# A vision tower on one core: patches in two buffers, later loads at the end of layer 0, and distances and values written to DRAM by ACT

## Chip, cores and metric

The kernel is one program on one core of a Trainium2 chip. The metric is the device time of the whole program in microseconds, and lower is better. All arithmetic is in float32.

## What is computed

32 images of 3 x 96 x 96 are cut into 36 patches of 16 x 16, embedded into 256 features and given a class token, so that an image is 37 rows. Two layers of attention and a mixture of 8 experts follow. The change touches only the first stage, "layer 0": the embedding and two attentions. Cut to what matters:

```python
h = tok(x)                                     # patches @ W + b
h = concat([cls_tok, h], axis=1)               # 37 rows per image
h = h + L0_attn(layernorm(h))                  # "rel": scores + rel_q + rel_k, softmax, @ v, @ Wo, layernorm
#   rel_q = einsum('bhld,lrd->bhlr', q, pos_emb)   pos_emb = dist_emb[l - r + M - 1]
#   rel_k = einsum('bhrd,lrd->bhlr', k, pos_emb)
h = h + L0_ffn(layernorm(h))                   # "causal": causal attention, then top-2 experts of 8
h = h + L1_attn(layernorm(h))                  # cosine attention
h = h + L1_ffn(layernorm(h))                   # attention, then top-2 experts with a capacity
```

## The kernel before

**Tiling.** The images go in 11 groups of 3 (`GROUPS`), a group being 111 rows (`TOK`). Each engine runs a hand-written instruction stream; semaphores join them. Layer 0 is a software pipeline of 18 turns (`TURNS0 = GROUPS + 7`). In turn t the engines work on the embedding and the projections of group t, the distances and the scores of rel attention of group t-1, its softmax and output of groups t-2 and t-3, and causal attention of groups t-3 to t-7. `in_work(g)` leaves out groups that don't exist.

**Relative distances.** PE multiplies k (`distances(t, 0)`, at the end of turn t) and q (`distances(t - 1, 1)`, in the next turn) of a group by a table of distances. ACT copies the products out of PSUM into `sb_mid` (L1165, two copies for k, later two for q). They are written to DRAM whole (`distances_out`, L493, to `scratch_k` and `scratch_q`) and read back skewed (`distances_in`, L515, six transfers for each of the two). POOL adds the two (`rel_sum`), DVE adds that to the scores (`scores_in`), and PE's `distances(t, 0)` waits for it.

**Values.** Both attentions send their values through DRAM as well: ACT copies them from PSUM (`values_kept`, L1103, into `sb_y_rows` for rel and `sb_x_T` for causal), `values_out` writes them (L472), and `values_in` reads them back in another layout (L482, two transfers). One semaphore for each attention, `s_v_moved`, counts all three transfers of a group, `V_MOVES = 48`. `values_out` of group n waits until it stands at 48 n, so until the read of group n-1 has landed: the DRAM tensor is then free.

**The order on SP.** In turn t SP issues: the patches of group t (after the embedding of t-1, which frees the only buffer), `distances_out` k, `values_out` rel, `distances_out` q, `distances_in` k and q, `values_in` rel, `values_in` causal of group t-5, `values_out` causal of group t-4. A wait on SP holds up all that stands behind it. The later weights (`late_loads`, nine transfers, 2 MB and more) are issued before turn 2, and the weights of the first two experts (8 transfers, 4 MB) before turn 3.

**The order on ACT.** In turns 3 to 10 it first issues `empty_slots` (L1200), which fills 1.25 MB of DRAM from a constant. Then, besides smaller copies: distances k, queries, exponentials, values rel, distances q, `ctx_T` of causal, `probs_T` of rel, `values_kept` of causal group t-4, then `ctx_T(a1)` (L1154), `probs_T(a2)`, `copy_in(a1)`, exponentials of causal, and `keys_kept(a1)`. PE needs `ctx_T(a1)` before `scores(a1)`, which stands before the transposes, projections and k distances of the turn.

Of the kernel before, what the change touches and what calls it, by code (L numbers as in the profile page):

```python
# [21 lines left out]
IMAGES, PER = 32, 3  # L22
GROUPS = -(-IMAGES // PER)
# [53 lines left out]
def build_tower(nc, A):  # L77
    ctx = ExitStack()
    with ctx:
# [3 lines left out]
        def sem(name):  # L83
            return ctx.enter_context(nc.semaphore(name))
# [180 lines left out]
        patches_flat = x_rows[:].rearrange("p t e -> p (t e)")[:, 0:PK * TOK]  # L265
        patches = patches_flat.rearrange("p (k t) -> p k t", t=TOK)
# [27 lines left out]
        s_patch = sem("s_patch")  # L294
# [35 lines left out]
        for n in ("exp", "chosen", "rank_psum", "position", "slots"):  # L330
# [30 lines left out]
                      (wr1[:], A["wr1"])]  # L361
        N_CONST, N_REST = len(rel_loads), len(causal_loads) + len(late_loads)
# [100 lines left out]
        def _(sp):  # L463
            def load(pairs, done):
                for dst, src in pairs:
                    sp.dma_start(dst, src).then_inc(done, 16)

            def values_out(L, n):

                after(sp, L["s_v_moved"], V_MOVES * n, V_MOVES * GROUPS)  # L470
                sp.wait_ge(L["s_v2"], n + 1)
                sp.dma_start(L["v_dram"][0:PAD, :], L["v2"]).then_inc(L["s_v_moved"], 16)  # L472

# [10 lines left out]
            def patches_in(n):  # L484
                if n > 0:
                    sp.wait_ge(s_tok, n)
                    sp.dma_start(patches_flat, A["xT"][n].rearrange("p k t -> p (k t)")).then_inc(s_patch, 16)

            def distances_out(n, i, way):

                sp.wait_ge(s_qe, 4 * n + (2 if way == "k" else 4))
                after(sp, s_relsum, n)
                sp.dma_start(rel_scratch[way], qe_all[:, i, :]).then_inc(s_qe_out[i], 16)  # L493
# [23 lines left out]
            def first_layer(t):  # L517

                if in_work(t):
                    patches_in(t)  # L520
                if in_work(t - 1):
                    distances_out(t - 1, 1, "k")
                    values_out(a1, t - 1)
                    distances_out(t - 1, 0, "q")
                    distances_in(t - 1, 1, "k")
                    distances_in(t - 1, 0, "q")
                    values_in(a1, t - 1)
                if in_work(t - 5):
                    values_in(a2, t - 5)
                if in_work(t - 4):  # L530
                    values_out(a2, t - 4)

            sp.dma_start(patches_flat, A["xT"][0].rearrange("p k t -> p (k t)")).then_inc(s_patch, 16)
# [3 lines left out]
            first_layer(0)  # L537
            first_layer(1)
            load(late_loads, s_rest)
            first_layer(2)  # L540
            load_expert(sp, m0, 0, 0, s_weights[0])
            load_expert(sp, m0, 1, 1, s_weights[1])
            for t in range(3, TURNS0):
                first_layer(t)
# [58 lines left out]
        def _(pe):  # L603
# [99 lines left out]
            def embed(n):  # L703

                pe.wait_ge(s_patch, 16 * (n + 1))
                for k in range(PK):
                    last = nc.tensor.matmul(tokens_psum, patches[:, k, :], wtok[:, k, :],  # L707
                                            start=(k == 0), stop=(k == PK - 1))
                last.then_inc(s_tok, 1)
# [127 lines left out]
            pe.wait_ge(s_patch, 16)  # L837
            hold_clock(bank[6], 8, wtok[:, 0:2, :].rearrange("p k e -> p (k e)"))
            pe.wait_ge(s_const, 16 * N_CONST)
            for t in range(TURNS0):  # L840
                if t == 3:
                    pe.wait_ge(s_rest, 16 * N_REST)
                first_layer(t)
            rank(m0)
# [227 lines left out]
        def _(act):  # L1072
# [32 lines left out]

            def own_rows(L):

                blocks = L["qM"][:].rearrange("p c j (i k) -> p c (j i) k", k=SEQ)
                return blocks[:, :, 0:PER * PER:PER + 1, :]
# [95 lines left out]
            def first_layer(t):  # L1205
                if in_work(t - 3) and t - 3 < EXPERTS:
                    empty_slots(t - 3)
                if in_work(t - 1):
                    distances(t - 1, (0, 1))
                    queries_kept(a1, t - 1, "a_bq")  # L1210
                if in_work(t - 2):
                    exps(a1, t - 2)
                if in_work(t - 1):
                    values_kept(a1, t - 1)
                if in_work(t - 4):
                    keys_kept(a2, t - 4, "f_bk")
                if in_work(t - 7):
                    normed_T(t - 7, router0_psum)
                if in_work(t - 1):
                    distances(t - 1, (2, 3))  # L1220
                if in_work(t - 7):
                    rows_kept(a2, t - 7, t - 7)
# [8 lines left out]
                if in_work(t - 4):  # L1231
                    values_kept(a2, t - 4)
                if in_work(t - 2):
                    ctx_T(a1, t - 2, "a_bv")
# [144 lines left out]
        def _(dve):  # L1379
# [379 lines left out]
            for t in range(TURNS0 - 1):  # L1759
                if t == 3:  # L1760
                    dve.wait_ge(s_rest, 16 * N_REST)
                    carry_dve()
                first_layer(t)

# [628 lines left out]
```

## Time and profile before

| | us |
|---|---|
| median of 3 runs | 997.42 |
| the runs | 990.1, 997.42, 998.17 |
| the profiled execution, its time | 1000.75 |
| the profiled execution, its span | 999.1 |
| PE busy in the span | 792.3 |
| DVE busy | 444.5 |
| ACT busy | 333.3 |
| POOL busy | 235.6 |

The span runs from the first to the last instruction of one execution. Busy time counts no waits and no issuing of DMAs. Layer 0 takes about the first 345 us of the span, and the experts and layer 1 the rest. Between the groups of rows below, "turn n" is the turn in which PE embeds group n.

### The profile page before, as it was taken

The page shows a single profiled execution, that of the slowest core. Times are in us where ns is not written, and L with a number is a line of the kernel's source. Part 1 is how long each engine was busy: PE and PEld are TensorE (multiplying, and loading weights), DVE is VectorE, ACT ScalarE, POOL GpSimd, SP SyncE. Part 2 cuts the span into 40 slices and gives each one's busy share as a digit, 9 for nine tenths or more (in the row PEclk, how much of TensorE's full clock was granted, in tenths as well). Part 3 has the DMA queues.
Part 4 walks back from the last instruction along what each step waited for, and adds up shares of the span by engine and source line. Part 5 has one row for each costly group of instructions (what it writes and reads, how often), then busy time and mean ns, then how long its engine had stood idle before and what let it go on. Part 6 is the DMA issues. An engine that isn't in the chain of part 4 may idle for free.

```text
span 999.1 us, 18568 instructions
## 1 busy us (share of the span) xinstructions
PE 792.3 (79%) x6680; PEld 620.7 (62%) x6681; DVE 444.5 (44%) x1166; ACT 333.3 (33%) x753; POOL 235.6 (24%) x368
## 2 busy tenths in 40 slices
PE   5676779797886745989989696999999976799940
PEld 3564667585675415768868564777778763377730
DVE  3233767585966420101101113688788754211135
ACT  0323445464643101222233321465555530011101
POOL 2112223241411070000000012243342213400064
PEclk9767999898977676999989997899999988799985
DMA  6776776766511431241061630000000001235422
GB/s 218 203 252 198 206 192 178 182 170 186 131 36 40 138 92 33 88 157 42 21 221 42 220 122 23 10 20 9 14 14 6 2 1 41 75 99 192 151 91 76
DMA packets 84760, 104.73 MB, mean 105 GB/s; under 512 B 54392, under 2 KB 66280, under 8 KB 81908
## 3 DMA queue, kind: packets, MB, share of 16 engines
q1 hardware_dynamic: 79012, 77.33, 26.0%
q0 software_dynamic: 5376, 12.87, 4.1%
q10 hardware_dynamic: 304, 13.63, 3.9%
q8 instruction: 43, 0.70, 0.3%
q14 instruction: 25, 0.20, 0.1%
HBM read 75.16 MB, written 43.50 MB: 119 GB/s over the span
## 4 chain that ended last, share of the span: by engine, by line
PE 50%; DMA 12%; DVE 11%; issue 11%; SPq 5%; POOL 5%; ACT 4%; DVEq 1%; POOLq 0%; ACTq 0%
PE banks L873 7%; PE banks L861 6%; PE banks L625 5%; DMA sb_x_rows<-in_xT 4%; PE banks L913 4%; PE banks L921 4%; PE banks L707 3%; DMA scratch_k<-sb_mid 3%; PE banks L959 3%; POOL XS_dram L2098 2%; PE banks L699 2%; SPq L515 2%; PE banks L668 2%; PE banks L984 2%; PE banks L654 2%
## 5 line engine op out<-in xcount | busy, mean ns | idle before, releaser
L873 PE MATMUL banks<-sb_x_T,sb_w_up 128*128 128x256 f32 (+1 forms) x448 | 101.2, 362 | 15.1 <-issue 15.1
L1266 ACT ACTIVATE sb_mid<-banks,sb_b_up 128x256 f32<-128x256 f32 x112 | 52.8, 474 | 159.1 <-PE banks L873 159.1
L873 PEld LDWEIGHTS banks<-sb_x_T,sb_w_up 128*128 128x128 f32 x448 | 81.3, 201 | 28.9 <-issue 18.6
L861 PE MATMUL banks<-sb_w_dn,sb_mid 128*128 128x256 f32 x368 | 96.4, 382 | 0.0
L1849 DVE TENSOR_SCALAR sb_x_T<-banks,sb_cols 128x256 f32<-128x256 f32 x30 | 14.9, 537 | 176.7 <-issue 150.1
L861 PEld LDWEIGHTS banks<-sb_w_dn,sb_mid 128*128 128x128 f32 x368 | 67.3, 193 | 7.5
L707 PE MATMUL banks<-sb_wtok,sb_x_rows 128*111 128x256 f32 x132 | 45.7, 517 | 25.1 <-DMA sb_x_rows<-in_xT 20.7
L609 PE MATMUL banks<-sb_mats 128*128 128x512 f32 (+1 forms) x134 | 60.2, 594 | 0.0
L2122 POOL DMA_DIRECT2D XS_dram<-sb_y_rows x14 | 10.1, 718 | 201.5 <-DVE sb_y_rows L1863 201.5
L707 PEld LDWEIGHTS banks<-sb_wtok,sb_x_rows 128*111 128x111 f32 x132 | 31.3, 246 | 36.9 <-issue 21.2
L625 PE MATMUL banks<-sb_causal_xT,sb_mats 128*128 128x111 f32 x352 | 49.2, 299 | 5.8 <-ACT sb_causal_xT L1076 4.9
L625 PEld LDWEIGHTS banks<-sb_causal_xT,sb_mats 128*128 128x128 f32 x352 | 47.4, 213 | 9.5 <-ACT sb_causal_xT L1076 7.3
L2098 POOL DMA_INDIRECT XS_dram<-sb_SRC,sb_slot x44 | 42.0, 955 | 41.2 <-issue 41.2
L913 PE MATMUL banks<-sb_x_T,sb_w_up 128*128 128x384 f32 x128 | 44.8, 505 | 1.2 <-DVE sb_x_T L1876 1.2
L1276 ACT ACTIVATE sb_mid<-banks 128x384 f32<-128x384 f32 x32 | 15.7, 491 | 86.7 <-PE banks L913 86.7
L921 PE MATMUL banks<-sb_w_dn,sb_mid 128*128 128x256 f32 x192 | 43.9, 379 | 0.0
L609 PEld LDWEIGHTS banks<-sb_mats 128*128 128x128 f32 x134 | 26.8, 203 | 27.0 <-issue 25.9
L1876 DVE COPY sb_x_T<-banks 128x768 f32<-128x768 f32 x8 | 7.7, 957 | 75.8 <-PE banks L901 75.8
L921 PEld LDWEIGHTS banks<-sb_w_dn,sb_mid 128*128 128x128 f32 x192 | 35.9, 190 | 6.3
L913 PEld LDWEIGHTS banks<-sb_x_T,sb_w_up 128*128 128x128 f32 x128 | 25.3, 199 | 17.8 <-issue 3.4
L1165 ACT ACTIVATE sb_mid<-banks 111x584 f32<-111x584 f32 x44 | 26.5, 654 | 27.4 <-PE banks L722 27.4
L1146 ACT ACTIVATE sb_causal_pT<-banks 96x444 f32<-96x444 f32 x44 | 21.2, 532 | 41.2 <-PE banks L678 41.2
(296 smaller groups left out, 1611.1 us busy)
## 6 DMA issues: line engine op xcount, KB each, us to landing
sb_w_up<-in_e_w SPq DMA_DIRECT2D x8, 1024.0 KB, 5.4
sb_w_dn<-in_e_w SPq DMA_DIRECT2D x8, 1024.0 KB, 7.7
scratch_k<-sb_mid SPq DMA_DIRECT2D x11, 511.0 KB, 5.3
scratch_q<-sb_mid SPq DMA_DIRECT2D x11, 511.0 KB, 5.3
sb_w_up<-in_g_w SPq DMA_DIRECT2D x8, 512.0 KB, 4.3
sb_w_dn<-in_g_w SPq DMA_DIRECT2D x8, 512.0 KB, 5.1
sb_x_rows<-XS_dram SPq DMA_DIRECT2D x15, 256.0 KB, 2.8
sb_x_rows<-in_xT SPq DMA_DIRECT2D x11, 333.0 KB, 4.3
```

Of the source, the lines that this page charges most:

```text
L609: nc.tensor.matmul(free[:, 0:wide_], dense[:, 0:128], dense[:, 0:wide_], start=True, stop=True)
L625: last = nc.tensor.matmul(dst[:, m * TOK:(m + 1) * TOK], mat(f"{p}_W{w}", c, m * 128, (m + 1) * 128), L["xT"][:, c, :], start=(c == 0), st ...
L707: last = nc.tensor.matmul(tokens_psum, patches[:, k, :], wtok[:, k, :], start=(k == 0), stop=(k == PK - 1))
L861: return nc.tensor.matmul(bank[5 + t][:, 0:E], mid[:, f, t * TILE:(t + 1) * TILE], w_dn[b][:, f * E:(f + 1) * E], start=(f == 0), stop=(f ...
L873: last = nc.tensor.matmul(bank[f % RING][:, 0:n * TILE], w_up[b][:, at:at + 128], x_T[:, c, 0:n * TILE], start=(c == 0), stop=(c == CT - 1))
L913: last = nc.tensor.matmul(bank[f % RING][:, 0:CHUNK], w_up[b][:, at:at + 128], x_T[:, c, :], start=(c == 0), stop=(c == CT - 1))
L921: last = nc.tensor.matmul(bank[6 + t // 2][:, t % 2 * E:(t % 2 + 1) * E], mid[:, f, t * TILE:(t + 1) * TILE], w_dn[b][:, f * E:(f + 1) * E ...
L959: last = nc.tensor.matmul(dst, ln["xT"][:, c, :], mat(f"l_W{w}", c), start=(c == 0), stop=(c == CT - 1))
L1146: last = nc.scalar.activation(L["pT"][:, 4 * i:4 * i + 4, :].rearrange("p t q -> p (t q)"), L["pT_psum"][i][0:CK, 0:4 * TOK], ACT.Copy)
L1165: nc.scalar.activation(qe[:, i, :].rearrange("p (r t g h) -> p t g r h", t=HALVES, g=2, h=DIST)[:, pair], banks8[0:TOK, at:at + 2, 0:REL * ...
L1266: nc.scalar.activation(mids[0][:, f, :], bank[f % RING][:, 0:STEP], ACT.Gelu, bias=b_up[b][:, f:f + 1])\
L2098: pool.indirect_dma_start(out=M["XS"], out_offset=bass.IndirectOffsetOnAxis(ap=slot[:, at:at + 1], axis=0), in_=SRC_pad[:, g * E:(g + 1) * ...
```

## The change

- The patches get a second buffer, in the half of `kb_flat` that layer 0 doesn't use, and a semaphore each. SP issues the patches of group t+1 at the head of turn t, and waits only for the embedding of t-1.
- `distances_out` and `values_out` go from SP's stream to ACT's, each directly behind the copy that makes its data, with the same waits.
- `late_loads` go to the head of turn 11 and the experts' first weights to the head of turn 12. PE and DVE wait for the late loads at the end of layer 0 instead of in turn 3.

```diff
-        patches_flat = x_rows[:].rearrange("p t e -> p (t e)")[:, 0:PK * TOK]
+        patches_flat = [x_rows[:].rearrange("p t e -> p (t e)")[:, 0:PK * TOK], kb_flat[:, PER * E:PER * E + PK * TOK]]
+        LATE = GROUPS
...
             def patches_in(n):
-                if n > 0:
-                    sp.wait_ge(s_tok, n)
-                    sp.dma_start(patches_flat, A["xT"][n].rearrange("p k t -> p (k t)")).then_inc(s_patch, 16)
+                if n > 1:
+                    sp.wait_ge(s_tok, n - 1)
+                sp.dma_start(patches_flat[n % 2], A["xT"][n].rearrange("p k t -> p (k t)")).then_inc(s_patch[n % 2], 16)
...
             def first_layer(t):                                   (SP)
-                if in_work(t):
-                    patches_in(t)
+                if in_work(t + 1):
+                    patches_in(t + 1)
                 if in_work(t - 1):
-                    distances_out(t - 1, 1, "k")
-                    values_out(a1, t - 1)
-                    distances_out(t - 1, 0, "q")
                     distances_in(t - 1, 1, "k")
                     distances_in(t - 1, 0, "q")
                     values_in(a1, t - 1)
                 if in_work(t - 5):
                     values_in(a2, t - 5)
-                if in_work(t - 4):
-                    values_out(a2, t - 4)
...
+            for t in range(TURNS0):
+                if t == LATE:
+                    sp.wait_ge(s_rest, 16 * len(causal_loads))
+                    load(late_loads, s_rest)
+                if t == LATE + 1:
+                    load_expert(sp, m0, 0, 0, s_weights[0])
+                    load_expert(sp, m0, 1, 1, s_weights[1])
                 first_layer(t)
...
+            def values_out(L, n):                                 (ACT)
+                after(act, L["s_v_moved"], V_MOVES * n, V_MOVES * GROUPS)
+                act.wait_ge(L["s_v2"], n + 1)
+                act.dma_start(L["v_dram"][0:PAD, :], L["v2"]).then_inc(L["s_v_moved"], 16)
+
+            def distances_out(n, i, way):                         (ACT)
+                act.wait_ge(s_qe, 4 * n + (2 if way == "k" else 4))
+                after(act, s_relsum, n)
+                act.dma_start(rel_scratch[way], qe_all[:, i, :]).then_inc(s_qe_out[i], 16)
...
                     distances(t - 1, (0, 1))
+                    distances_out(t - 1, 1, "k")
                     queries_kept(a1, t - 1, "a_bq")
...
                     values_kept(a1, t - 1)
+                    values_out(a1, t - 1)
...
                     distances(t - 1, (2, 3))
+                    distances_out(t - 1, 0, "q")
...
                     values_kept(a2, t - 4)
+                    values_out(a2, t - 4)
                 if in_work(t - 2):
                     ctx_T(a1, t - 2, "a_bv")
```

## Rows read from the trace of the kernel before

**Rows 1.** Waits of PE, 0 to 480 us: total us, times, longest us.

```profile
PE banks L707 <- DMA sb_x_rows<-in_xT: 20.7, 4, 8.1
```

**Rows 2.** Waits of SP, 100 to 265 us.

```profile
SPq L472 <- DMA sb_causal_vB<-values_causal: 24.2, 6, 8.5
```

**Rows 3.** Timeline of SP's issues, turn 7: start us, us, then what.

```profile
164.18 0.32 SPq L493 DMA_DIRECT2D scratch_k<-sb_mid  x1
166.05 4.71 SPq L472 DMA_DIRECT2D values_rel<-sb_y_rows  x1
...
173.30 3.42 SPq L515 DMA_DIRECT2D sb_mid<-scratch_k  x6
176.85 2.42 SPq L515 DMA_DIRECT2D sb_mid<-scratch_q  x6
179.37 0.97 SPq L482 DMA_DIRECT2D sb_rel_vB<-values_rel  x2
180.44 0.86 SPq L482 DMA_DIRECT2D sb_causal_vB<-values_causal  x2
183.78 0.31 SPq L472 DMA_DIRECT2D values_causal<-sb_x_T  x1
```

**Rows 4.** Timeline of ACT, turn 7; in brackets the idle time before and its releaser.

```profile
161.37 0.75 ACTq L1200 DMA_DIRECT2D XS_dram<-in_c_spare  x1
...
162.95 1.21 ACT L1165 ACTIVATE sb_mid<-banks 111x584 f32<-111x584 f32 x2 [0.99 <-PE banks L722]
...
172.85 0.38 ACT L1103 ACTIVATE sb_x_T<-banks 111x256 f32<-111x256 f32 x1
174.86 0.60 ACT L1154 ACTIVATE sb_rel_cT<-banks,sb_cols 128x111 f32<-128x111 f32 x2 [1.63 <-PE banks L690]
```

**Rows 5.** SP's timeline, turns 5 and 11: write of distances k, write of causal values.

```profile
120.52 0.38 SPq L493 DMA_DIRECT2D scratch_k<-sb_mid  x1
...
137.84 0.31 SPq L472 DMA_DIRECT2D values_causal<-sb_x_T  x1
...
259.31 0.31 SPq L493 DMA_DIRECT2D scratch_k<-sb_mid  x1
...
275.29 0.31 SPq L472 DMA_DIRECT2D values_causal<-sb_x_T  x1
```

**Rows 6.** Timeline of ACT: the copies of distances k in turns 5 and 11.

```profile
117.62 1.21 ACT L1165 ACTIVATE sb_mid<-banks 111x584 f32<-111x584 f32 x2 [4.21 <-PE banks L722]
...
258.08 1.21 ACT L1165 ACTIVATE sb_mid<-banks 111x584 f32<-111x584 f32 x2 [0.99 <-PE banks L722]
```

**Rows 7.** Timeline of ACT, turns 2 and 3: ctx_T of rel, then the next k copies.

```profile
59.48 0.60 ACT L1154 ACTIVATE sb_rel_cT<-banks,sb_cols 128x111 f32<-128x111 f32 x2 [0.82 <-PE banks L690]
...
70.41 1.21 ACT L1165 ACTIVATE sb_mid<-banks 111x584 f32<-111x584 f32 x2 [2.36 <-PE banks L722]
...
90.40 0.60 ACT L1154 ACTIVATE sb_rel_cT<-banks,sb_cols 128x111 f32<-128x111 f32 x2 [0.82 <-PE banks L690]
...
96.90 1.21 ACT L1165 ACTIVATE sb_mid<-banks 111x584 f32<-111x584 f32 x2 [0.99 <-PE banks L722]
```

**Rows 8.** Busy time by stretch: start:end, length, busy us (instructions) of PE, PEld, DVE, ACT, POOL, granted clock as a fraction, DMA share, GB/s.

```profile
59.50:71.60 12.10, 10.81 (x90) 8.66 (x90) 3.60 (x8) 2.72 (x8) 2.76 (x3) 0.58 0.82 288
90.40:98.10 7.70, 7.00 (x96) 5.79 (x97) 4.65 (x8) 3.53 (x10) 4.26 (x5) 1.00 0.55 170
194.50:199.90 5.40, 5.39 (x14) 3.89 (x14) 0.00 (x0) 0.00 (x0) 0.00 (x0) 0.50 0.59 62
```

**Rows 9.** Timeline of SP, turn 3: the patches, behind the expert weights.

```profile
65.42 0.44 SPq L487 DMA_DIRECT2D sb_x_rows<-in_xT  x1
```

**Rows 10.** Timeline of PE: the embeddings of turns 3 and 8.

```profile
82.83 4.99 PE L707 MATMUL banks<-sb_wtok,sb_x_rows 128*111 128x256 f32 x12 [8.09 <-DMA sb_x_rows<-in_xT]
...
194.51 5.43 PE L707 MATMUL banks<-sb_wtok,sb_x_rows 128*111 128x256 f32 x12 [5.02 <-DMA sb_x_rows<-in_xT]
```

**Rows 11.** The tile scratch_k: its write, from issue to landing, 11 of them.

```profile
DMA to landing us min/median/max: 3.3/5.3/12.3
```

More of the change, by code:

```diff
@@ L263, in build_tower @@
         picked2 = kb_flat[0:TOK, 0:2 * GROUPS * EXPERTS].rearrange("p (k g e) -> p k g e", k=2, e=EXPERTS)
-        patches_flat = x_rows[:].rearrange("p t e -> p (t e)")[:, 0:PK * TOK]
-        patches = patches_flat.rearrange("p (k t) -> p k t", t=TOK)
+        patches_flat = [x_rows[:].rearrange("p t e -> p (t e)")[:, 0:PK * TOK], kb_flat[:, PER * E:PER * E + PK * TOK]]
+        patches = [p.rearrange("p (k t) -> p k t", t=TOK) for p in patches_flat]
         qe_all = mid_flat[0:PAD, 0:2 * REL * HEADS].rearrange("p (i r) -> p i r", i=2)
@@ L293, in build_tower @@
         s_rest = sem("s_rest")
-        s_patch = sem("s_patch")
+        s_patch = [sem(f"s_patch{i}") for i in range(2)]
         s_tok = sem("s_tok")
@@ L466, in load @@
                     sp.dma_start(dst, src).then_inc(done, 16)
[L468 to L472, printed above, removed]
             def values_in(L, n):
@@ L484, in patches_in @@
             def patches_in(n):
-                if n > 0:
-                    sp.wait_ge(s_tok, n)
-                    sp.dma_start(patches_flat, A["xT"][n].rearrange("p k t -> p (k t)")).then_inc(s_patch, 16)
[L489 to L493, printed above, removed]
+                if n > 1:
+                    sp.wait_ge(s_tok, n - 1)
+                sp.dma_start(patches_flat[n % 2], A["xT"][n].rearrange("p k t -> p (k t)")).then_inc(s_patch[n % 2], 16)
             def distances_in(n, i, way):
@@ L529, in first_layer @@
                     values_in(a2, t - 5)
-                if in_work(t - 4):
-                    values_out(a2, t - 4)
-            sp.dma_start(patches_flat, A["xT"][0].rearrange("p k t -> p (k t)")).then_inc(s_patch, 16)
+            patches_in(0)
             load(embed_loads, s_wtok)
@@ L536, in _ @@
             load(causal_loads, s_rest)
[L537 to L543, printed above, removed]
+            for t in range(TURNS0):
[5 more added lines that the diff above has]
+                    load_expert(sp, m0, 1, 1, s_weights[1])
                 first_layer(t)
@@ L703, in embed @@
             def embed(n):
-                pe.wait_ge(s_patch, 16 * (n + 1))
+                pe.wait_ge(s_patch[n % 2], 16 * (n // 2 + 1))
                 for k in range(PK):
-                    last = nc.tensor.matmul(tokens_psum, patches[:, k, :], wtok[:, k, :],
+                    last = nc.tensor.matmul(tokens_psum, patches[n % 2][:, k, :], wtok[:, k, :],
                                             start=(k == 0), stop=(k == PK - 1))
@@ L836, in _ @@
             pe.wait_ge(s_wtok, 16)
-            pe.wait_ge(s_patch, 16)
+            pe.wait_ge(s_patch[0], 16)
             hold_clock(bank[6], 8, wtok[:, 0:2, :].rearrange("p k e -> p (k e)"))
@@ L840, in _ @@
             for t in range(TURNS0):
-                if t == 3:
-                    pe.wait_ge(s_rest, 16 * N_REST)
+                if t == 4:
+                    pe.wait_ge(s_rest, 16 * len(causal_loads))
                 first_layer(t)
+            pe.wait_ge(s_rest, 16 * N_REST)
             rank(m0)
@@ L1104, in values_kept, with values_out, distances_out @@
                     .then_inc(L["s_v2"], 1)
+            def values_out(L, n):
+                after(act, L["s_v_moved"], V_MOVES * n, V_MOVES * GROUPS)
+                act.wait_ge(L["s_v2"], n + 1)
+                act.dma_start(L["v_dram"][0:PAD, :], L["v2"]).then_inc(L["s_v_moved"], 16)
+            def distances_out(n, i, way):
+                act.wait_ge(s_qe, 4 * n + (2 if way == "k" else 4))
+                after(act, s_relsum, n)
+                act.dma_start(rel_scratch[way], qe_all[:, i, :]).then_inc(s_qe_out[i], 16)
             def own_rows(L):
@@ L1759, in _ @@
             for t in range(TURNS0 - 1):
-                if t == 3:
-                    dve.wait_ge(s_rest, 16 * N_REST)
+                if t == 4:
+                    dve.wait_ge(s_rest, 16 * len(causal_loads))
                     carry_dve()
                 first_layer(t)
+            dve.wait_ge(s_rest, 16 * N_REST)
+            carry_dve()
             def entries(link_, k):
```

## The prediction

> **What bounds the kernel now.** I read first PE's waits, since PE is the busiest engine: in layer 0 its longest wait for a transfer that the change touches is for patches, 20.7 us in four turns (3, 6, 8 and 10), up to 8.1 at a time [rows 1]. Next the order on SP, because the patches were issued late, not moved slowly: SP reaches them only behind the write of the causal values, and that write stands waiting until the read-back of the group before has landed, 24.2 us in six turns [rows 2]. The reader should see in SP's turn 7 one unbroken chain [rows 3]: write of distances k, its landing, six reads of k, six of q, two reads of rel values, two of causal values, their landing, and only then the write of the next causal values, the step that ends a turn on SP. Then ACT in the same turn [rows 4]: its copy of those causal values starts at 172.85 and is done at 173.2, 10.6 us before SP is let through at 183.78. ACT loses nothing by that today; it goes on with ctx_T of rel at 174.86. So layer 0 holds two loops of nearly equal length, the one of PE and ACT and the one of SP, tied loosely. From the k copies of turn 5 (done at 117.62 + 1.21 = 118.8) to those of turn 11 (259.3) six turns take 140.5 us, 23.4 each [rows 6].
>
> **The change part by part.**
>
> *Patches early.* The second buffer lets them be issued a turn ahead. The four waits can go, 20.7 us as a ceiling [rows 1], and PE's matmuls after such a pause get faster: the 12 of turn 8 took 5.43 us [rows 10] at a granted clock of 0.50 of 2.4 GHz, its lower level of 1.2 [rows 8]. Three of the four waits lie in turns 5 to 11 and are already part of the 23.4 us a turn; I count them there. Turn 3 is by itself (below).
>
> *Later weights.* Today the patches are issued behind the expert weights, at 65.42, and reach PE at 82.83, after 8.09 us of idle [rows 9, 10]. With the loads gone turn 3 starts up to 8.1 us sooner. What is late next is the read-back of the distances: k leaves ACT at 70.41 + 1.21 = 71.6 [rows 7] and needs about the 17.3 us of turn 5 [rows 5] before all is back and summed, so to 89; the k copies of the next turn, now done at 98.1 [rows 7], can't be done much before 92.5. I take 5.5 us, ends 3 and 8. In turn 11 and 12 the loads run beside work that has no patches to wait for; the reads of causal values queue behind 4 MB there. Beside the 17.4 us from 65.42 to 82.83 that the same weights cost the patches [rows 9, 10], the reads of turn 12 are issued about 13 us after the weights; I take 0, end +3.
>
> *Writes on ACT.* Two of the four waits that move are harmless: the distances wait for ACT's own copy and for a sum that PE's order has already required; the rel values wait for a read-back of the turn before. The fourth is not. The write of causal values of group t-4 waits for the read-back of group t-5, and SP issues that read-back in the same turn t, behind both distance reads, which themselves need the k and q writes of that turn. The wait that SP serves today moves to ACT. Queued behind it there are ctx_T of rel, the transposed probabilities of causal, the copy of the next group's rows, the causal exponentials and the keys; PE's rel scores wait for the first, and its projections and next k distances for the rest. The wait first applies in turn 5 (group 1).
>
> The new loop, from one k copy to the next:
> - k write issued to causal write let through: 17.3 us in turn 5, 16.0 in turn 11 [rows 5], 19.6 in turn 7 [rows 3]; four further turns lie at 16.8, 17.3, 19.3 and 25.5. The k write lands before the reads start, 9.1 us in turn 7 (164.18 to 173.30), with the 1.25 MB fill issued 2.8 us before it [rows 3, 4]. In the changed kernel that fill is always just ahead, now in the same queue, but the patches are not. I take 18.5, between turn 5 and turn 7; ends 16.0 and 19.6.
> - Write issued and ACT restarted: 0.5 (0.3 is a write's issue [rows 3]); ends 0.3 and 0.8.
> - ctx_T of rel to the end of the next k copies: 7.7 us in turn 3 at full clock (90.40 to 98.1), 12.1 in turn 2 (59.48 to 71.6) at 0.58 [rows 7, 8]. PE will come out of a pause: after distances q it has some 8 us of work and then nothing until ACT is through, about 6 us. After the 5.02 us pause of turn 8 the clock stood at 0.50 for 5.4 us [rows 8, 10]. I take 9.5, ends 7.7 and 12.1.
>
> That is 28.5 us against 23.4, +5.1 in each of six turns, +30.6. With all low ends it is 24.0, with all high ends 32.5, so +4 to +55. Turn 11 has the stall too: ACT is let through 16.0 us after the k write against ctx_T's 10.7 after the k copy in turn 7 (164.16 to 174.86), 5.3 and the issue, of which PE's own wait for the distances covers some; +4, ends 0 and 6. In turns 12 to 14 no distances are left and the wait is short: 0.
>
> *ACT's own issuing.* In turns 1 to 4, before the stall, two to four writes of 0.3 to 0.4 us a turn, each behind a drained copy, lie on ACT's way to the next q copy: +3, ends 0 and 5. In later turns the stall covers them.
>
> A rule of the skill bears on the gain of a second issuing engine. The rows show that SP's issue of the rel values took 4.71 us, 4.7 us behind ACT's fill [rows 3, 4]. The Trainium skill, "DMA: Bandwidth & Descriptors", section "Issuing engines are not separate DMA queues", says that issuing from several engines only saves the sequencer's issue time. By that rule the writes land no sooner on ACT's queue, and the sum stays as it is; had they landed in a separate lane, the first term would fall by some 4 us a turn. The row agrees, as far as the two queues visibly disturb each other.
>
> **The sum.** +30.6 + 4 - 5.5 + 3 = +32.1 us. On the profiled execution's 1000.75 that is 1032.9; the median of the runs stands 3.3 lower, so 997.4 + 32.1 = 1029.5.
>
> **The rivals.**
>
> *The loop closes in time (faster).* If the freed SP brings the read-back sooner, because k is written at once and lands in 4.3 us (between the least, 3.3, and the median, 5.3 [rows 11]), the first term is 4.3 + 3.4 + 2.4 + 1.0 + 3.3 = 14.4 (reads as in turn 7 [rows 3], last term 180.44 to 183.78). With 0.3 and 7.7 the turn is 22.4: six turns give -6, turn 3 gives -8, the issuing +2, together -12, so 985. The point from which it decides is a new loop of 23.4 us. For it: in turns 6, 8 and 10 SP is late with the k write today, so the measured turns hold some slack. Against it: the fill ahead of k (9.1 us in turn 7), and a stall of 6 us or more between ACT's copy and SP's release in every one of turns 5 to 11. Chance 0.10. Between it and the forecast, within 1% (about what a measurement of this kernel can tell from no change), a loop of about 23.5 to 25: 0.12.
>
> *ACT is also held in issuing (still slower).* The second write that ACT issues after its own fill may be held like SP's 4.71 us [rows 3], in each of turns 4 to 10; that puts the q copies, and with them the q reads, some 4 us later, of which 1 to 2 us come behind the k reads; with the lower clock for the whole of ctx_T to k copies (12.1) the turn is 32.5. That gives +55 and 1050. Chance 0.18. The Trainium skill, "Perfetto Trace Analysis", section "DMA Instruction — HWDGE (DVE, Sync)", has the descriptor generator locked by one sequencer at a time and the lock wait inside the profiled issue; by that ACT's writes would wait for SP's, which is this rival.
>
> *The change doesn't do what it says.* The patches could still be late if SP reached the head of a turn late. But they are then issued about 13 us or more ahead of their use, and 333 KB landed from turn 3's full queue in 17.4 us at the very worst. Chance 0.03, inside the slower cases.
>
> **How the numbers follow.** Forecast (1010 to 1045) 0.57, held in issuing 0.18 with the patches' case beside it 0.03, within 1% 0.12, faster 0.10. The range leaves out the faster case and the top of the slow one: 1004 to 1050. Faster by over 1%: 0.10; within 1%: 0.12; slower by over 1%: 0.78.
>
> **What would show it.** PE's waits for patches gone. On ACT, in turns 5 to 11, an idle time of 8 us or more between the causal value copy and ctx_T of rel, released by the read-back of causal values. k copies 28 us apart instead of 23.4. Turn 3's embedding near 76. PE idle before rel scores, lower clock behind it. The prediction is wrong if the distances are back within 15 us of the k write, or if ACT's pause turns out to lie in time that PE spends on other work.

## The result, and the profile after

The changed kernel takes 1033.98 us, the median of four runs (1025.43, 1031.61, 1036.35, 1036.68). Beside it the kernel before takes 993.76 (988.66, 990.1, 997.42, 998.17; three of these gave the 997.42 from which the forecast was worked). The ratio is 1.0392, with a 95% interval of 1.0301 to 1.0482: slower by 4%, inside the forecast range and 4.5 us above the forecast of 1029.5. Here and below a ratio compares only the faster executions of each kernel, so it can differ a little from the ratio of the two medians. The profiled execution took 1036.35 with a span of 1034.7, against 1000.75 and 999.1.

The longest wait of PE, 0 to 480 us (total us, times, longest us). It answers to [rows 1]:

```profile
PE banks L638 <- issue: 43.7, 7, 7.7
```

The wait for patches is gone, all 20.7 us of it. In its place PE stands idle seven times ahead of the rel scores (L638), 43.7 us in all. "Issue" means that the profile found no releaser for this wait; ACT's side names it. The longest wait of ACT, 100 to 330 us:

```profile
ACT sb_rel_cT L1151 <- DMA sb_causal_vB<-values_causal: 59.2, 7, 9.7
```

The wait that SP had, 24.2 us in six turns [rows 2], is now ACT's, and it is longer: 59.2 us in the seven turns 5 to 11. The line names ctx_T, because issuing a write isn't counted as work. What ACT stood at was the write of the causal values ahead of it. ACT's timeline in turn 7 shows it, against [rows 4]:

```profile
171.72 1.20 ACT L1162 ACTIVATE sb_mid<-banks 111x584 f32<-111x584 f32 x2 [1.85 <-PE banks L706]
172.95 0.32 ACTq L1101 DMA_DIRECT2D scratch_k<-sb_mid  x1
...
182.04 0.38 ACT L1088 ACTIVATE sb_x_T<-banks 111x256 f32<-111x256 f32 x1
191.07 0.31 ACTq L1095 DMA_DIRECT2D values_causal<-sb_x_T  x1
191.42 0.60 ACT L1151 ACTIVATE sb_rel_cT<-banks,sb_cols 128x111 f32<-128x111 f32 x2 [9.00 <-DMA sb_causal_vB<-values_causal]
...
202.19 1.20 ACT L1162 ACTIVATE sb_mid<-banks 111x584 f32<-111x584 f32 x2 [2.08 <-PE banks L706]
```

The values are copied by 182.4, and their write goes out at 191.07. SP's timeline of the same turn, against [rows 3], shows what lies between:

```profile
180.80 3.31 SPq L504 DMA_DIRECT2D sb_mid<-scratch_k  x6
184.21 2.10 SPq L504 DMA_DIRECT2D sb_mid<-scratch_q  x6
186.41 0.80 SPq L477 DMA_DIRECT2D sb_rel_vB<-values_rel  x2
187.30 0.86 SPq L477 DMA_DIRECT2D sb_causal_vB<-values_causal  x2
188.21 0.43 SPq L482 DMA_DIRECT2D sb_kb_flat<-in_xT  x1
```

From the k write at 172.95 it is 7.85 us to the first read of k, 7.4 to the end of SP's issues of causal reads at 188.16, and 2.9 to their landing at 191.07: 18.1 us. The patches, behind it all, are nonetheless a turn early. PE in that pause and behind it:

```profile
184.22 0.94 PE L662 MATMUL banks<-sb_ident,sb_causal_pr 111*96 111x111 f32 x8
192.12 2.53 PE L638 MATMUL banks<-sb_rel_kB,sb_rel_qM 32*111 32x74 f32 x48 [6.97 <-issue]
...
195.75 3.72 PE L609 MATMUL banks<-sb_rel_xT,sb_mats 128*128 128x111 f32 x16 [0.17 <-ACT sb_rel_xT L1061]
```

The same busy times by stretch, with the columns of [rows 8], for the pause and for the way from ctx_T to the k copies:

```profile
184.20:192.10 7.90, 0.94 (x8) 0.74 (x9) 5.09 (x10) 0.68 (x3) 4.54 (x6) 0.74 0.74 169
192.10:202.20 10.10, 9.91 (x89) 8.41 (x90) 3.10 (x6) 3.60 (x9) 0.00 (x0) 0.53 0.23 82
```

PE works 0.94 of 7.9 us, and then 10 us at a granted clock of 0.53, close to its lower level of 1.2 GHz. Where the clock is full the same 48 scores take 1.41 us, and the same 16 projections 2.01.

The k copies on ACT's timeline in turns 4, 5 and 11 answer to [rows 6, 7]:

```profile
90.90 1.20 ACT L1162 ACTIVATE sb_mid<-banks 111x584 f32<-111x584 f32 x2 [0.99 <-PE banks L706]
...
112.04 1.21 ACT L1162 ACTIVATE sb_mid<-banks 111x584 f32<-111x584 f32 x2 [4.59 <-PE banks L706]
...
291.10 1.20 ACT L1162 ACTIVATE sb_mid<-banks 111x584 f32<-111x584 f32 x2 [1.93 <-PE banks L706]
```

From turn 5 (done at 113.25) to turn 11 (292.30) six turns take 179.05 us, 29.84 each against 23.4. That accounts for all: turn 5 is 5.6 us early (118.83 before), six turns add 179.05 - 140.46 = 38.6, and turn 11 adds 2.3 up to the first step behind layer 0, the matmuls that rank the tokens (340.07 before, 375.35 after): -5.6 + 38.6 + 2.3 = +35.3, and the span grew by 35.6. The late loads (277 to 282 us) and the expert weights (306 to 311 us) have no price that stands out, but none of a few us is ruled out either: from the k copies of turn 11 to the ranking it is 80.8, 76.6 and 76.9 us in three executions without them and without ACT's wait, and 79.3 in the kernel before with only the loads moved.

**A measure for what follows.** The kernel from the ranking on isn't touched, yet its length varies from one execution to the next: 659.0 us before, 659.4 after, and 649.7 to 662.9 in the runs below. So each experiment is read by its median against the kernel before on the same chip, and by the distance of its k copies from turn 5 to turn 11, "a turn".

### The profile page after: what moved, and what is told of

The parts are those of the page before. It is cut to its first block, busy times and chain, and to the rows that moved or that the text cites. A ratio compares the mean times of both kernels' runs of the same rounds, so it can differ in the third digit from the quotient of the medians.

```text
span 1034.7 us, 18570 instructions
## 1 busy us (share of the span) xinstructions
PE 809.3 (78%) x6680; PEld 637.2 (62%) x6681; DVE 447.6 (43%) x1167; ACT 334.4 (32%) x753; POOL 234.6 (23%) x368
## 4 chain that ended last, share of the span: by engine, by line
PE 56%; issue 15%; DVE 10%; ACT 6%; POOL 5%; DMA 5%; SPq 2%; DVEq 1%; ACTq 1%; POOLq 0%
PE banks L609 7%; PE banks L858 7%; PE banks L846 6%; PE banks L898 4%; PE banks L906 4%; PE banks L638 3%; PE banks L691 3%; PE banks L944 3%; PE banks L683 2%; POOL XS_dram L2101 2%; PE banks L652 2%; PE banks L617 2%; PE banks L969 2%; PE banks L662 1%; PE banks L952 1%
## 5 line engine op out<-in xcount | busy, mean ns | idle before, releaser
L858 PEld LDWEIGHTS banks<-sb_x_T,sb_w_up 128*128 128x128 f32 x448 | 81.8, 202 | 28.9 <-issue 18.5
L638 PE MATMUL banks<-sb_rel_kB,sb_rel_qM 32*111 32x74 f32 x528 | 24.4, 356 | 45.8 <-issue 43.7
L638 PEld LDWEIGHTS banks<-sb_rel_kB,sb_rel_qM 32*111 32x111 f32 x528 | 22.6, 266 | 47.9 <-issue 45.5
L609 PE MATMUL banks<-sb_rel_xT,sb_mats 128*128 128x111 f32 x176 | 37.6, 401 | 3.9 <-ACT sb_rel_xT L1061 3.7
L609 PEld LDWEIGHTS banks<-sb_rel_xT,sb_mats 128*128 128x128 f32 x176 | 35.1, 305 | 7.0 <-ACT sb_rel_xT L1061 4.1
```

Source lines behind the costliest of these rows:

```text
L609: last = nc.tensor.matmul(dst[:, m * TOK:(m + 1) * TOK], mat(f"{p}_W{w}", c, m * 128, (m + 1) * 128), L["xT"][:, c, :], start=(c == 0), st ...
L638: last = nc.tensor.matmul(dst, L["qM"][rows_, c, j, :], L["kB32"][rows_, c, j * SEQ:(j + 1) * SEQ, :], start=(j == 0 and c == 0), stop=(j ...
L858: last = nc.tensor.matmul(bank[f % RING][:, 0:n * TILE], w_up[b][:, at:at + 128], x_T[:, c, 0:n * TILE], start=(c == 0), stop=(c == CT - 1))
```

## The experiments

The theory: the write of causal values waits for the read-back of the group before, and on ACT this wait closes a loop, k copies, k write, reads, causal reads, causal write, ctx_T, scores, projections, k copies, that is longer than the turn was. The rivals: ACT is held in issuing; the write belongs on SP but other parts of the change cost too; or the low clock, not the wait, is what costs.

### One part undone, and each part alone

**Only the causal write back on SP.** Everything else stays as changed.

```diff
             def first_layer(t):                                   (SP)
...
                 if in_work(t - 5):
                     values_in(a2, t - 5)
+                if in_work(t - 4):
+                    values_out(a2, t - 4)
...
                     values_kept(a2, t - 4)                        (ACT)
-                    values_out(a2, t - 4)
```

> The changed kernel with one write put back: the causal values' write to DRAM is issued by SP again, after the causal read-back of the same turn; patches, late loads, the distance writes and the rel values' write stay as changed. If ACT's wait for the causal read-back is the whole cost, the pause ahead of ctx_T of rel goes, k copies lie 21 to 22.5 us apart instead of 29.8, and the time falls below the kernel before: 980 us (970 to 990). If ACT's own issuing of writes or the new queue behind the fill costs the time, k copies stay over 25 us apart and the time over 1010 us.

Measured: 978.08 us against 990.45, ratio 0.9873 (0.9821 to 0.9925). The k copies are 20.96 us apart. One moved write carries more than the whole loss; the rest of the change is worth 1.3%.

**Only the causal write moved to ACT**, in the kernel before: the same two lines the other way round.

> The kernel before with one write moved: the causal values' write goes from SP to ACT, behind its copy. Patches, loads and the other writes stay on SP as before. If this wait on ACT is the cost, k copies lie 28 to 31 us apart in turns 5 to 11 and the time is 1035 us (1025 to 1048), as slow as the whole change or slower. If the cost comes from the sum of the moves, the time stays under 1010 us.

Measured: 1037.56 us, ratio 1.0561 (1.0453 to 1.067), k copies 29.3 us apart. The waits of ACT (100 to 330 us) and of PE (0 to 480) are those of the changed kernel, by its own line numbers:

```profile
ACT sb_rel_cT L1158 <- DMA sb_causal_vB<-values_causal: 62.8, 7, 9.8
```

```profile
PE banks L652 <- issue: 45.4, 7, 7.8
```

Undoing and doing agree: this one write is the cause. The other parts give back what lies between 1.056 and 1.039, though these two intervals touch.

**Only the second patch buffer**, in the kernel before: `patches_flat` and `s_patch` as in the change's diff, and on SP

```diff
-                if in_work(t):
-                    patches_in(t)
+                if in_work(t + 1):
+                    patches_in(t + 1)
```

> The kernel before with the patches in two buffers, issued a turn ahead, and nothing else changed. If PE's waits for patches were real time, the turns 5 to 11 fall from 23.4 to about 22 us, and turn 3 gains little since the distances still land behind the expert weights: 985 us (978 to 992). If the read-back of the distances stands right behind the patches, the time is that of the kernel before within 5 us.

Measured: 987.52 us, ratio 1.0007 (0.9947 to 1.0068): no gain that can be measured. The waits of PE (0 to 480 us) say where it may have gone:

```profile
PE banks L722 <- DVE sb_rel_sc L1448: 20.5, 8, 11.0
```

PE no longer waits for patches. But its wait ahead of the k distances, for the scores to which the summed distances are added, went from 6.5 us (three times, before) to 20.5: two thirds of the 20.7 us came back there. Most of that is a single wait, in turn 4:

```profile
97.02 1.33 PE L722 MATMUL banks<-sb_relk,sb_rel_kT 32*111 32x146 f32 x16 [11.02 <-DVE sb_rel_sc L1448]
```

The expert weights are still issued before turn 3 here, and the k write behind them (66.91) lands only by 81.97. So the 8.09 us that PE lost ahead of turn 3's embedding are lost ahead of the k distances of turn 4 instead, and the k copies start at 98.42, no earlier than before (96.90). In turns 5 to 11 it is otherwise. The waits for distances are 9.5 us where they were 6.5, the 12.6 us of waits for patches are gone, and the k copies lie 21.15 apart instead of 23.4. That gain of 13 us is in the trace and not in the median. The profiled execution was the fastest of ten (974.43), and some 9 us of that lie behind the ranking (649.7 against 659.0), where nothing was changed; what differs between executions stays open.

**Only the later loads**, in the kernel before: the two `if t == LATE` blocks and the waits as in the change's diff.

> The kernel before with the late loads at the head of turn 11 and the expert weights at the head of turn 12, and nothing else changed. Theory: turn 3 loses its 8.1 us wait for patches and the turns after it are as before: 5 to 8 us faster, about 987 us. Rival: the 4 MB delay the causal values' reads in turn 12, which cost what turn 3 gives: within 3 us of the kernel before.

Measured: 985.73 us, ratio 0.9998 (0.9954 to 1.0042). The k copies of turn 4 start at 93.26 instead of 96.90 [rows 7], and those of turn 5 at 113.89 instead of 117.62: 3.7 us come forward, which is under what the median resolves. But by turn 11 they lie 12.3 us ahead (245.78 against 258.08), 21.98 apart, and the stretch behind the ranking happened to be the longest of all in this execution (662.9 us), which hides part of that in its total. So medians and traces disagree: by the medians neither the buffer nor the loads bring a gain alone, while together, with three writes on ACT, they bring 1.3%; by the one trace of each, a turn falls from 23.4 to 21.15 and 21.98 alone and to 20.96 together. The traces say that the gains overlap; how large each is in the median isn't shown.

### Is it the wait, or the clock behind it?

**The kernel before once more**, unchanged, to see how typical its first trace was.

> The kernel before, once more, for a second profile. Its spread in single runs is 978 to 1000 us. If the first profile (1000.75) is typical of layer 0, turn 11's k copy starts near 258 us and patches cost PE some 20 us in four waits. If the three patch waits of turns 6, 8 and 10 come and go from run to run, turn 11's k copy starts near 246 to 250 us, and little is left for the second patch buffer to win.

Measured: 987.73 us in a single run, k copies from 114.19 (turn 5) to 254.20 (turn 11), 23.3 apart. Turn 11 lies between the two expectations, but its lead on the first trace is there in turn 5 already (114.19 against 117.62). So the 23.4 stands, and so do the waits for patches:

```profile
PE banks L707 <- DMA sb_x_rows<-in_xT: 25.0, 6, 11.3
```

**PE kept busy in the pause.** The changed kernel with seven filler matmuls of 128x512 ahead of the rel scores (the 14 counts halves, and the profile records 14). They write to a PSUM bank that isn't in use.

```diff
                 if in_work(t - 1):
+                    if 5 <= t <= GROUPS:
+                        hold_clock(bank[6], 14)
                     after(pe, a2["s_added"], t - 3)
                     after(pe, a1["s_cT"], t - 1)
                     scores(a1, t - 1)
```

> The changed kernel with seven 128x512 matmuls into a free bank put before the rel scores in turns 5 to 11, some 6 us of work that falls into PE's pause; the wait on ACT stays. If the lower clock behind the pause makes ctx_T to k copies 11.6 us long instead of 7.7, that stretch falls to 8 to 9 us, k copies lie 26 to 27 us apart instead of 29.8, and the time is 15 to 20 us shorter than the changed kernel's, about 1015 us. If the stretch is long for another reason, the time stays at 1030 us or above.

Measured: 1019.81 us against 995.16, ratio 1.0253 (1.0204 to 1.0301), k copies 27.44 apart instead of 29.84. ACT's wait stays (64.1 us, seven times). PE's timeline in turns 6 and 8:

```profile
144.21 6.19 PE L593 MATMUL banks<-sb_mats 128*128 128x512 f32 x14
151.85 1.41 PE L638 MATMUL banks<-sb_rel_kB,sb_rel_qM 32*111 32x74 f32 x48 [1.45 <-issue]
...
154.22 3.72 PE L609 MATMUL banks<-sb_rel_xT,sb_mats 128*128 128x111 f32 x16 [0.17 <-ACT sb_rel_xT L1063]
...
208.00 1.41 PE L638 MATMUL banks<-sb_rel_kB,sb_rel_qM 32*111 32x74 f32 x48 [1.53 <-issue]
...
210.28 2.01 PE L609 MATMUL banks<-sb_rel_xT,sb_mats 128*128 128x111 f32 x16 [0.35 <-ACT sb_rel_xT L1063]
```

In turn 6 the scores are back at 1.41 us, from 2.53, but the projections still take 3.72, and from ctx_T (151.15) to the end of the k copies (161.90) it is 10.75 us. In turn 8, and likewise in turns 5, 7 and 9, the projections are at 2.01 too, the granted clock is full, and the same stretch takes 7.8 us. The mean of the six turns is 8.8, against 11.6 in the changed kernel, inside the 8 to 9 expected; the distance of the k copies, 27.44, is a little over the 26 to 27 expected, since the clock fell in two turns. In the four in which it held they lie 26.13 apart on average, and 29.55 in the same turns of the changed kernel. So the clock is over half of the price there, 3.4 us, and the pause itself the 2.7 that remain above 23.4. Both hang on the wait: without it, below, a turn takes 20.0 us.

### Where the wait costs nothing, and without it

**The write at the end of ACT's turn**, still on ACT, still with its wait:

```diff
                     values_kept(a2, t - 4)
-                    values_out(a2, t - 4)
...
                     keys_kept(a1, t, "a_bk")
+                if in_work(t - 4):
+                    values_out(a2, t - 4)
```

> The changed kernel, with ACT's write of the causal values moved from directly behind their copy to the end of ACT's turn, behind the keys of rel. The wait stays on ACT, and the write goes on being issued by ACT; only what is queued behind it changes: no longer ctx_T, the transposes' copies, the copy of the next rows and the keys, but only the next k copies. Theory: the cost is what stood behind the wait, not the wait or the engine. The read of causal values lands about 18.2 us after the k write, and ACT reaches the end of its turn about 16.7 us after it where nothing holds it up; the next k copies come at 19.3. So the wait is 1.5 us long and costs 0 to 1 us a turn: k copies 20 to 22 us apart, 975 to 987 us, PE's idle before the rel scores gone. Rival: any wait for the read-back on ACT starts a loop that keeps its length (18 us of loop and what follows it): k copies 25 or more apart, 1000 us or more.

Measured: 978.96 us against 991.41, ratio 0.9899 (0.9852 to 0.9945), k copies 21.77 apart. ACT's timeline:

```profile
169.51 0.60 ACT L1111 ACTIVATE sb_rel_kT<-banks,sb_cols 128x111 f32<-128x111 f32 x2 [0.42 <-PE banks L609]
172.94 0.31 ACTq L1095 DMA_DIRECT2D values_causal<-sb_x_T  x1
173.29 0.76 ACTq L1197 DMA_DIRECT2D XS_dram<-in_c_spare  x1
174.15 1.20 ACT L1162 ACTIVATE sb_mid<-banks 111x584 f32<-111x584 f32 x2 [4.05 <-issue]
```

The same write, the same wait and the same engine, with less behind it: the kernel goes from 1.039 to 0.990 of the time before. ACT still stands from 170.1 to 172.94, and the k copies come 1.8 us a turn later than in the version below, which has no such wait. So it isn't quite free, since the k copies are queued behind it.

**Two DRAM tensors for the causal values**, in the changed kernel. The reads count on their own semaphore, the writes on two others, and the write of group n waits for the read-back of group n-2.

```diff
+        a2["v_drams"] = [a2["v_dram"],
+                         nc.dram_tensor("values_causal1", [V_ROWS, HPC * E], F32, kind="Internal").ap()]
+        a2["s_v_wrote"] = [sem(f"causal_v_wrote{i}") for i in range(2)]
...
             def values_out(L, n):                                 (ACT)
+                if L is a2:
+                    after(act, L["s_v_moved"], 32 * (n - 1), 32 * GROUPS)
+                    act.wait_ge(L["s_v2"], n + 1)
+                    act.dma_start(L["v_drams"][n % 2][0:PAD, :], L["v2"]).then_inc(L["s_v_wrote"][n % 2], 16)
+                    return
```

> The changed kernel with all four writes on ACT, but two DRAM tensors for the causal values in turn, and semaphores of their own for writes and reads, so that the write of a group waits only for the reads of the group before the last. Nothing else is changed. If the wait on ACT, and not the write on ACT, is the cost, ACT's pause ahead of ctx_T of rel goes, k copies lie 20.5 to 22 us apart, and the time is 977 us (968 to 987), like that of the first experiment. If ACT's writes themselves hold up the turn, the time is over 1010 us.

Measured: 968.96 us against 995.16, ratio 0.9758 (0.9714 to 0.9801), k copies 19.98 apart. This is the fastest version by its median, faster than both kernels. ACT's timeline in one turn, and below it rows of the chain that ended last over the same turn (start us, us, what), show what limits it now:

```profile
156.70 0.31 ACTq L1107 DMA_DIRECT2D values_causal<-sb_x_T  x1
157.29 0.60 ACT L1167 ACTIVATE sb_rel_cT<-banks,sb_cols 128x111 f32<-128x111 f32 x2 [0.68 <-PE banks L681]
...
166.42 1.20 ACT L1178 ACTIVATE sb_mid<-banks 111x584 f32<-111x584 f32 x2 [2.22 <-PE banks L713]
```

```profile
147.15 8.22 DMA scratch_k<-sb_mid
155.39 0.30 SPq L511
...
161.05 0.31 SPq L511
161.40 1.76 DMA sb_mid<-scratch_q
163.16 0.07 issue
163.23 1.44 POOL sb_mid L2084
164.69 0.85 DVE sb_rel_sc L1465 x2
165.54 0.04 issue
165.59 0.81 PE banks L713 x16
166.44 0.53 issue
166.97 0.66 ACT sb_mid L1178
167.65 8.15 DMA scratch_k<-sb_mid
```

The causal write goes out 0.1 us behind its copy, and ctx_T is released by PE. The chain is now the distances' own round: 8.2 us for k to land, 6.0 for SP's twelve reads, 1.8 for the last to land, and POOL's sum, DVE's, PE's next k distances and ACT's copy of them, 20.5 us from one k write to the next.

### What each of the other parts is worth, once the wait is gone

**One patch buffer again**, with two DRAM tensors.

```diff
-                if in_work(t + 1):
-                    patches_in(t + 1)
+                if t > 0 and in_work(t):
+                    patches_in(t)
```

> The version with two DRAM tensors for the causal values, but with one buffer for the patches: they are issued at the head of the turn that uses them, after the embedding of the group before, as in the kernel before. Theory: the patches were late in the kernel before only because SP stood waiting to write the causal values. With that gone SP comes to the head of a turn some 9 us before PE's embedding (the last read of causal values is issued at 163.6, the embedding starts at 172.2 in the version with both buffers), and the patches need about 7. PE waits for patches under 5 us in all of turns 5 to 11, the k copies stay 20 to 20.8 us apart, and the time is 968 to 977. Rival: the second buffer is worth having by itself: PE waits for patches 2 us or more in each turn, the k copies are 22 or more apart and the time is 980 or above.

Measured: 976.27 us against 991.41, ratio 0.9899 (0.978 to 1.0018), k copies 21.2 apart. Neither theory is met cleanly. PE waits for patches in two turns, 5.9 us in all, once much longer than I had allowed for. PE's and SP's timelines around it:

```profile
219.65 5.05 PE L698 MATMUL banks<-sb_wtok,sb_x_rows 128*111 128x256 f32 x12 [3.78 <-DMA sb_x_rows<-in_xT]
```

```profile
207.87 0.43 SPq L489 DMA_DIRECT2D sb_x_rows<-in_xT  x1
```

The patches were issued 11.8 us ahead, 0.7 us behind ACT's fill (207.21), and still came late. The embedding then took 5.05 instead of 2.84 us. The second buffer is cover for such a turn. Whether it is worth something in the median these runs don't settle. The version with both buffers and nothing else different has the ratio 0.9758, measured on another chip, and the two intervals overlap; the version below, on the same chip, has both buffers and 970.94 us, but it moves three writes as well.

**The distances' and rel values' writes back on SP**, with two DRAM tensors; only the causal write stays on ACT.

```diff
             def first_layer(t):                                   (SP)
                 if in_work(t - 1):
+                    distances_out(t - 1, 1, "k")
+                    values_out(a1, t - 1)
+                    distances_out(t - 1, 0, "q")
                     distances_in(t - 1, 1, "k")
```

> The version with two DRAM tensors for the causal values, with the writes of the distances (k and q) and of the rel values back on SP, in the order of the kernel before, ahead of the reads; only the write of the causal values stays on ACT. Theory: moving these three writes to ACT was worth nothing by itself, because the reads of the distances stand behind their landing anyway: k copies 20 to 21 us apart, 966 to 976 us. Rival: SP's issue of the rel values is held behind ACT's fill as in the kernel before (4.71 us in turn 7), the q write comes later by that, and with it the reads: k copies 21.5 or more apart in the turns with the fill, 978 to 990 us.

Measured: 970.94 us, ratio 0.9835 (0.9784 to 0.9886), k copies 20.65 apart. SP's timeline:

```profile
149.43 0.31 SPq L488 DMA_DIRECT2D scratch_k<-sb_mid  x1
151.40 5.21 SPq L482 DMA_DIRECT2D values_rel<-sb_y_rows  x1
156.70 0.38 SPq L488 DMA_DIRECT2D scratch_q<-sb_mid  x1
158.11 5.56 SPq L528 DMA_DIRECT2D sb_mid<-scratch_k  x6
```

Of turns 5 to 10 SP is held at the rel values in three, 5.21 us here and 3.90 and 5.15 in two others, and takes 0.31 to 0.38 in the rest. And yet a turn is only 0.7 us longer than with the writes on ACT: the k reads start 8.7 us behind the k write here, and 8.2 us behind it in turn 7 of the version with the writes on ACT. By the medians the three writes that could move without a long wait are worth under 1%, and the two intervals touch, so a gain isn't shown.

**The fill moved behind the q write**, with two DRAM tensors, because the k write lands late behind ACT's 1.25 MB fill (7.2 us in the median).

```diff
                 if in_work(t - 3) and t - 3 < EXPERTS:
-                    empty_slots(t - 3)
...
                     distances_out(t - 1, 0, "q")
+                if in_work(t - 3) and t - 3 < EXPERTS:
+                    empty_slots(t - 3)
```

> As the kernel with two DRAM tensors, and the 1.25 MB fill is issued behind the write of distances q instead of at the head of ACT's turn. If the fill ahead of distances k in ACT's queue delays the read-back, k lands in about 4.5 us instead of 6.5, PE's waits for the summed distances shrink, and the time is 3 to 8 us under the kernel with two DRAM tensors. If the fill only shares the engines and delays nothing that PE waits for, the two are the same within 3 us; if it now delays the distances' reads and the values, it is slower by up to 5 us.

Measured: 993.13 us, ratio 1.0001 (0.9964 to 1.0039), k copies 23.67 apart: a miss, 24 us slower than without this edit. SP's and POOL's timelines, to be held against the chain of the version without it:

```profile
164.31 3.19 SPq L511 DMA_DIRECT2D sb_mid<-scratch_k  x6
170.85 3.24 SPq L511 DMA_DIRECT2D sb_mid<-scratch_q  x6
```

```profile
179.75 1.44 POOL L2084 TENSOR_TENSOR sb_mid<-sb_mid 111x592 f32<-111x592 f32 x1 [3.65 <-DMA sb_mid<-scratch_q]
```

k does land in 3.3 us. But q, written at 167.16, used to land hidden behind the k reads; now SP stands from 167.5 to 170.85 for it. And from the last q read's issue to POOL it is 5.7 us (174.09 to 179.75) where it was 1.5 (161.72 to 163.23), with the fill running beside it. From the k write (160.96) to POOL's sum it is 18.8 us instead of 16.1. The fill costs at both places tried; ahead of k it overlaps a landing, behind q it lies on the step before the sum. That is 2.7 of the 4.9 us by which this turn is longer. From POOL's sum to the k copies it takes 5.4 us instead of 3.2, since PE came late to the k distances, with its projections at the lower clock behind a pause:

```profile
178.93 3.73 PE L616 MATMUL banks<-sb_rel_xT,sb_mats 128*128 128x111 f32 x16 [2.54 <-issue]
```

Over layer 0 PE's wait for the distances grew from 8.2 to 18.7 us, about half of the 22 us that six turns lost.

## Why the prediction was right

The mechanism came out as forecast, and the total nearer than its terms: errors of its terms partly cancel, which is luck, and the forecast was worked from a median of 997.4, where four runs gave 993.76. Against that the change cost 40.2 us by the medians and 35.6 in the profiled executions, for +32.1. By its own steps:

- *The mechanism.* As forecast: ACT waits in turns 5 to 11 for the read-back, released by the causal values, with ctx_T, scores and projections behind it. Shown by the trace and by the two experiments that undo and do this one move.
- *k write to causal write.* Forecast 18.5 us; 17.1 to 18.4 in the six turns, mean 17.9. The write's issue and restart: 0.35 for 0.5.
- *ctx_T to the end of the k copies.* Forecast 9.5; measured 11.6, between 10.96 and 11.97. This term was mis-sized. It was taken in the middle of 7.7 (full clock) and 12.1 (0.58), but the pause was longer than the one of turn 8 from which I argued, and the granted clock stood at 0.53 for nearly the whole way. The filler experiment shows the clock's part: with only the scores back at full pace the term is 10.75, and with the projections too, in four turns of six, 7.8.
- *The turn.* 29.84 us for 28.5, +38.6 for +30.6 over six. The 8 us too few here were partly made good by the start (3 us too late) and turn 11 (2 us too many), which is why the total misses by less: +35.3 us for +32.1 in the profiled execution.
- *The starts.* Turn 3 and the issuing together were -5.5 + 3 = -2.5; turn 5 was 5.6 early. The embedding of turn 3 starts at 73.40 (82.83 before), and the k copies of turn 4 are done at 92.1, close to the 92.5 named as the limit. ACT's issuing cost nothing that shows.
- *Turn 11 and the loads.* +4 and 0 forecast; +2.3 measured for both together, and no run parts them in the changed kernel.
- *The loop closes in time* needed k to land in 4.3 us and the causal write to follow 14.4 us behind the k write. k took 7.85 in turn 7 and 6.5 in the median. But its landing isn't the whole of it. In turn 5 the k reads started 3.85 us behind the k write and in turn 11, with no fill ahead, 3.34, and the causal write still came 17.7 and 16.0 us behind it, for SP then waited for q: in turn 5 the q write went out at 119.78, and the k reads were issued by 120.43, but the q reads only from 123.38. The rival's sum had no term for q.
- *ACT is also held in issuing.* Every write that ACT issued in the changed kernel took 0.31 to 0.37 us; none was held. The Trainium skill, "Perfetto Trace Analysis", section "DMA Instruction — HWDGE (DVE, Sync)", puts the wait for the shared descriptor generator inside the profiled issue. On SP, where the fill is ACT's, issues of 5.21 us are compatible with it; on ACT, behind its own fill, no run shows it.
- *Patches.* Not late in any turn, as forecast. The prediction counted three of their four waits inside the 23.4 us of a turn and claimed nothing for them in turns 5 to 11. In the changed kernel that holds, since ACT's wait sets the turn there. In the kernel before the same buffer alone brought the k copies from 23.4 to 21.15 us apart in its one trace, and nothing that shows in the median; turn 3's part of the wait came back in turn 4, as a wait for the distances.

## What to carry to other kernels

A wait that guards the reuse of a buffer belongs to the engine on which the least is queued behind it, or is taken away by a second buffer: with the write in the middle of ACT's turn the kernel was 4% slower, with the write at the turn's end or on SP 1% faster, and with two DRAM tensors 2.4% faster. Before a DMA is moved from SP's stream to a compute engine's, follow what it waits for round the whole turn: here that was the read-back that the same turn's distances hold up. And when a wait is priced, price the slower matmuls behind the pause too: keeping PE busy gave 2.4 us of the 6.4 a turn back in the mean, and 3.4 in the four turns of six in which the clock held.

## What the runs showed of the hardware

- The same write (the rel values) takes 0.31 us to issue on ACT behind ACT's own 1.25 MB fill, and on SP 4.71 us in turn 7 of the kernel before (up to 5.79 in its second trace) and up to 5.21 where these writes were put back on SP. There, in turns 5 to 10, it was held where it was issued 4.8 to 6.4 us behind the fill (three turns), and not at 7.4 to 9.3 us (three turns). That is no rule: in turn 4 of the same run it took 1.57 us at 7.3 us behind, and with the second patch buffer alone 2.10 at 10.7. Six k reads took 5.56 us to issue in turn 7 there, against 3.31 in turn 7 of the changed kernel.
- The write of the k distances lands in 3.3 us (median) with no fill ahead and in 7.2 with one. Moving the fill only moves the delay, and here to a place where it cost 24 us.
- Filler matmuls that ran for 6.19 us ahead of the scores kept the granted clock full through scores and projections in four of six turns (7.8 us from ctx_T to the k copies, 11.6 without filler). In the two others the clock fell before the projections. PE's idle time between filler and scores was 0.52 to 1.53 us where it held and 1.45 and 2.25 where it didn't, so this time alone doesn't tell the two apart.
